# A new step order for two interleaved sequences, and 26 bf16 products of ones at TensorE's start

**Trace summary.** One profiled execution on the slowest core, in us unless ns is written; L12 is line 12 of the kernel. 1 busy time (PEld: TensorE's weight loads), 2 busy tenths in 40 slices (PEclk: granted clock), 3 DMA queues, 4 the chain that ended last, 5 costly groups with the idle time before them and its releaser, 6 DMA issues. The chain is left out here.

```text
span 329.3 us, 4245 instructions; the slowest of 8 cores (323.5 to 329.3 us)
## 1 busy us (share of the span) xinstructions
PE 272.7 (83%) x1420; PEld 188.1 (57%) x1420; DVE 256.6 (78%) x397; ACT 187.0 (57%) x434; POOL 224.7 (68%) x135
## 2 busy tenths in 40 slices
PE   2995377966988899787779969979768998999995
PEld 1331223433544456446548658969446787789793
DVE  4445999999689989999965389893648999789532
ACT  2479889989596897375133753226057014616563
POOL 2304468774898999999954988915742983689395
PEclk9997599979799999999999986999959999999999
DMA  5903003211222131220000000000000000000002
GB/s 130 248 2 108 25 32 84 77 64 32 76 85 100 61 86 48 64 82 17 0 0 2 1 0 2 0 0 3 0 0 2 0 0 3 0 3 0 3 0 64
DMA packets 8341, 12.37 MB, mean 38 GB/s; under 512 B 950, under 2 KB 3638, under 8 KB 8192
## 3 DMA queue, kind: packets, MB, share of 16 engines
q1 hardware_dynamic: 8320, 12.11, 12.2%
HBM read 11.52 MB, written 0.59 MB: 37 GB/s over the span
## 5 line engine op out<-in xcount | busy, mean ns | idle before, releaser
L650 POOL TENSOR_TENSOR weighed<-hs,c_sb 128x1024 f32<-128x1024 f32 x32 | 76.9, 2412 | 17.3 <-DVE hs L845 10.6
L1248 PE MATMUL bank<-q_arena,early 128*128 128x128 f32 (+2 forms) x446 | 85.0, 344 | 3.8 <-POOL q_arena L546 2.3
L845 DVE TENSOR_TENSOR_SCAN hs<-d_a,bank 128x1024 f32<-128x1024 f32 x32 | 72.7, 2280 | 4.9 <-PE bank L1371 2.2
L1248 PEld LDWEIGHTS bank<-q_arena,early 128*128 128x128 f32 x446 | 63.3, 195 | 17.3 <-issue 6.0
L1248 PE MATMUL bank<-weighed,early 128*128 128x512 f32 x116 | 58.0, 628 | 7.7 <-POOL weighed L650 5.7
L1124 ACT ACTIVATE d_a<-q_arena,middle 128x511 f32<-128x511 f32 x64 | 42.2, 711 | 20.7 <-DVE hs L845 20.7
L1248 PEld LDWEIGHTS bank<-late,q_arena 128*128 128x128 f32 x388 | 48.1, 197 | 6.1 <-issue 2.1
L1248 PE MATMUL bank<-late,q_arena 128*128 128x128 f32 (+1 forms) x388 | 50.0, 281 | 1.6 <-DVE q_arena L891 1.2
L1248 PEld LDWEIGHTS bank<-weighed,early 128*128 128x128 f32 x116 | 20.7, 193 | 29.1 <-issue 18.3
L692 POOL TENSOR_TENSOR q_arena<-q_arena 128x512 f32<-128x512 f32 x22 | 27.9, 1269 | 8.4 <-DVE q_arena L1010 6.3
L1142 ACT ACTIVATE b_u<-q_arena 128x256 f32<-128x256 f32 x80 | 33.2, 494 | 0.0
(11 more groups left out here) (165 smaller groups left out, 405.1 us busy)
## 6 DMA issues: line engine op xcount, KB each, us to landing
c_sb<-c_rows SPq DMA_DIRECT2D x32, 256.0 KB, 3.1
late<-in_late SPq DMA_DIRECT2D x1, 1061.0 KB
q_xin<-in_x SPq DMA_DIRECT2D x2, 256.0 KB, 5.8
out<-q_xa SPq DMA_DIRECT2D x4, 128.0 KB, 1.9
rows<-in_rows SPq DMA_DIRECT2D x1, 336.0 KB, 9.4
early<-in_early SPq DMA_DIRECT2D x1, 325.0 KB, 4.7
middle<-in_middle SPq DMA_DIRECT2D x1, 273.0 KB, 7.0
conv_in_w<-in_conv_w SPq DMA_DIRECT2D x1, 256.0 KB, 6.8
```

The costliest lines, as they stand in the source:

```text
L650: pool.tensor_tensor(weighed[:, k % 2, :, :], hs[:, k % 2, :, :], c_sb[:, k % C_SLOTS, None, :].broadcast_to([P, HALVES, TOK]), ALU.mult) \
L845: dve.tensor_tensor_scan(hs[:, k % 2, :, :].rearrange("p h t -> p (h t)"), d_a[:, k % 2, :, :].rearrange("p h t -> p (h t)"), input_of(g). ...
L1248: return pe.matmul(out, lhsT, rhs, start=start, stop=stop)
```

**Old kernel.**

| what | us |
| --- | --- |
| median of three runs | 330.95 (330.88 to 332.02) |
| profiled execution, its own time | 331.16 |
| span of its slowest core (cores: 323.5 to 329.3) | 329.3 |
| PE busy in the span | 272.7 (83%) |
| DVE busy | 256.6 (78%) |
| POOL busy | 224.7 (68%) |
| ACT busy | 187.0 (57%) |

**Reference program.**

```python
# x: 16 sequences x 512 tokens x 128, float32
x = x + mamba(layernorm(x))             # "m"
x = x + ffn(layernorm(x))               # "a"
x = x + linear_attention(layernorm(x))  # "l"; its own result is y = x + out, layer-normed
x = x + ffn(layernorm(x))               # "c", the same weights as "a"

# mamba: 256 inner channels, 16 states
h = exp(dt * A) * h + dt * B_t * x_t    # over 512 tokens, per channel and state
y_t = sum(h * C_t, states) + Dp * xc    # then times silu(z), projected back to 128

# ffn: attention of the 16 heads of one token among each other, then 8 experts
h = rmsnorm(x)
q = h @ Wq;  k, v = split((h @ Wdown) @ Wup)
att = softmax(q_heads @ k_heads.T / sqrt(8))   # 16 x 16 for each token
x = x + (att @ v) @ Wo
h2 = rmsnorm(x)
gate = softmax(h2 @ Wg)
return x + sum_e gate[e] * (h2 @ We[e])
```

**Patch.** All four strings get another order, and some pieces another engine. On the whole, POOL goes from 22 to 17 `share` pieces, from 10 to 9 `pv` pieces and from 3 to 1 `y` pieces; DVE goes from 9 to 10 `score`, from 7 to 9 `sum`, from 6 to 7 `pv` and from 12 to 8 `gated` pieces; the others go to PE or ACT. The `ones` tile is filled first on DVE, and TensorE multiplies it with itself 26 times before it waits for the first weights. The semaphore of `ones` is now raised twice: after `ones` and after the other fills that were covered by it.

```diff
 VECTOR_PLAN = """
-m0.norm m0.taps m0.weights m1.norm m0.taps1 m0.xc:0 m0.xc:1 m0.rows m0.bc m0.z:0 m0.z:1 m0.bc_low m0.s:0 m0.s:1
-m0.dt:0 m0.dt:1 m0.u:0 m0.u:1 m0.bx:0 m0.scan:0 m0.bx:1 m0.scan:1 m1.xc:0 m0.bx:2 m0.scan:2 m1.xc:1 m0.scan:3 m1.z:0
...
-m1.scan:7 a0.qk:1 m1.scan:8 a0.qk:2 m1.scan:9 m1.bx:10 a0.shift:0 m1.scan:10 a0.score:1 a0.shift:1 m1.scan:11
-a0.score:2 a0.shift:2 a0.score:3 a0.shift:3 m1.scan:12 a0.pv:2 m1.bx:13 m1.scan:13 a0.sum:1 a0.sum:3 a0.total a0.o
-m1.scan:14 m1.scan:15 m1.gate a0.norm2 a0.logits a0.gate a0.gated:0 a1.norm a0.gated:3 a0.gated:4 a0.gated:5
-a0.gated:7 a0.y:0 a0.y:1 l0.norm a1.qk:0 a1.score:0 a1.shift:0 a1.qk:1 a1.score:1 a1.shift:1 a1.shift:2 a1.pv:1
...
+m0.norm m0.taps m1.norm m0.taps1 m0.rows m0.weights m0.xc:0 m0.xc:1 m0.bc m1.xc:0 m0.z:0 m0.z:1 m0.s:0 m0.s:1
+m0.bc_low m1.xc:1 m1.z:0 m0.dt:0 m0.dt:1 m0.u:0 m0.u:1 m0.bx:0 m1.z:1 m0.scan:0 m0.bx:1 m0.scan:1 m0.bx:2 m0.scan:2
...
+m1.bx:7 m1.scan:7 m1.scan:8 m1.scan:9 m1.bx:10 m1.scan:10 m1.scan:11 m1.scan:12 m1.bx:13 m1.scan:13 a0.qk:0 a0.qk:1
+a0.score:0 a0.shift:0 m1.scan:14 m1.scan:15 a0.score:1 a0.shift:1 a0.score:2 a0.shift:2 m1.gate a0.score:3 a0.shift:3
+a0.pv:1 a0.pv:3 a1.norm a0.sum:1 a0.sum:2 a0.total a0.o a0.norm2 a0.logits a0.gate a1.qk:0 a1.score:0 a1.shift:0
+a1.score:1 a1.shift:1 a1.qk:3 a1.pv:0 a1.shift:2 a1.score:3 a1.shift:3 a0.y:0 a0.y:1 a1.total l0.norm a1.pv:3 a1.sum:1
...
@@ VectorE
+            dve.memset(ones[:, :], 1.0).then_inc(s_ones.sem, 1)
             for s in seqs:
                 dve.memset(s.m_nT[:, 0:CONV - 1], 0.0)
                 dve.memset(s.dt_lo[96:P, :], 1.0)
                 dve.memset(s.latT[LAT:LAT + 1, :], 1.0)
             for h in range(HALVES):
-                dve.memset(d_a[:, :, h, 0:1], 0.0)
+                ins = dve.memset(d_a[:, :, h, 0:1], 0.0)
+            ins.then_inc(s_ones.sem, 1)
...
-            dve.memset(ones[:, :], 1.0).then_inc(s_ones.sem, 1)
@@ ScalarE
-                    act.wait_ge(s_ones.sem, 1)
+                    act.wait_ge(s_ones.sem, 2)
@@ TensorE
-            pe.wait_ge(s_early.sem, 16)
             pe.wait_ge(s_ones.sem, 1)
...
-            for _ in range(2):
-                mm(bank[:, bx_bank, :], ident, in_w[:, 0:TOK])
+            for _ in range(26):
+                mm(bank[:, bx_bank, :], ones[:, 0:P], ones[:, :])
+            pe.wait_ge(s_early.sem, 16)
+            pe.wait_ge(s_ones.sem, 2)
```

More of the change, by code:

```diff
@@ L41 @@
 POOL_PLAN = """
[L42 to L46, removed]
@@ L47 @@
-a1.share:7 l1.xb l1.rstd l0.out_rstd c0.rstd c0.rstd_ln c0.qk:2 c0.qk:3 c0.pv:0 c0.pv:1 l1.out_rstd c1.rstd c1.rstd_ln
-c1.qk:1 c1.qk:2 c0.rstd2 c1.pv:0 c1.pv:1 c0.xx1 c0.share:0 c0.share:1 c0.share:2 c0.share:3 c1.xx1 c1.rstd2 c0.share:4
-c0.share:5 c0.share:7 c1.share:0 c1.share:1 c1.share:3 c1.share:5 c1.share:7
+m0.rstd m1.rstd m0.pick m1.taps:0 m1.taps:1 m0.w:0 m0.w:1 m0.w:2 m0.w:3 m0.w:4 m0.w:5 m0.w:6 m0.w:7 m0.w:8 m0.w:9
+m0.w:10 m0.w:11 m0.w:12 m0.w:13 m1.u:1 m0.w:14 m0.w:15 m1.w:0 m1.w:1 m1.y:0 m1.w:2 m1.w:3 m1.w:4 m1.w:5 a0.rstd m1.w:6
@@ new lines @@
+m1.w:7 m1.w:8 m1.w:9 m1.w:10 m1.w:11 a0.rstd_ln a0.qk:2 m1.w:12 m1.w:13 m1.w:14 m1.w:15 a0.qk:3 a0.pv:0 a0.pv:2
+a1.rstd a1.rstd_ln a0.xx1 a0.rstd2 a1.qk:1 a1.qk:2 a0.share:2 a0.share:3 a0.share:4 a1.pv:1 a1.pv:2 l0.xb l0.rstd
+a1.rstd2 a1.xx1 a1.share:0 a1.share:1 a1.share:2 a1.share:3 a1.share:5 a1.share:7 l1.xb l1.rstd l0.out_rstd c0.rstd
+c0.rstd_ln c0.qk:2 c0.qk:3 c0.pv:0 c0.pv:1 l1.out_rstd c1.rstd c1.rstd_ln c1.qk:2 c1.qk:3 c0.rstd2 c1.pv:0 c1.pv:1
+c1.pv:3 c0.xx1 c0.share:3 c0.share:5 c1.rstd2 c0.share:7 c1.xx1 c1.share:0 c1.share:1 c1.share:2 c1.share:3 c1.share:5
@@ L50 @@
 """
 VECTOR_PLAN = """
-m0.norm m0.taps m0.weights m1.norm m0.taps1 m0.xc:0 m0.xc:1 m0.rows m0.bc m0.z:0 m0.z:1 m0.bc_low m0.s:0 m0.s:1
-m0.dt:0 m0.dt:1 m0.u:0 m0.u:1 m0.bx:0 m0.scan:0 m0.bx:1 m0.scan:1 m1.xc:0 m0.bx:2 m0.scan:2 m1.xc:1 m0.scan:3 m1.z:0
-m0.scan:4 m0.bx:5 m0.scan:5 m0.rows_low m1.z:1 m0.scan:6 m1.bc m0.scan:7 m0.bx:8 m0.scan:8 m1.s:0 m1.s:1 m0.scan:9
-m1.dt:0 m1.u:0 m1.dt:1 m0.scan:10 m0.bx:11 m0.scan:11 m0.scan:12 m0.scan:13 m0.bx:14 m0.scan:14 m1.bc_low m0.scan:15
-m1.scan:0 m1.bx:1 m1.scan:1 m0.gate m1.scan:2 m1.scan:3 a0.norm m1.bx:4 m1.scan:4 m1.scan:5 m1.scan:6 m1.bx:7
@@ L57 @@
-m1.scan:7 a0.qk:1 m1.scan:8 a0.qk:2 m1.scan:9 m1.bx:10 a0.shift:0 m1.scan:10 a0.score:1 a0.shift:1 m1.scan:11
-a0.score:2 a0.shift:2 a0.score:3 a0.shift:3 m1.scan:12 a0.pv:2 m1.bx:13 m1.scan:13 a0.sum:1 a0.sum:3 a0.total a0.o
-m1.scan:14 m1.scan:15 m1.gate a0.norm2 a0.logits a0.gate a0.gated:0 a1.norm a0.gated:3 a0.gated:4 a0.gated:5
-a0.gated:7 a0.y:0 a0.y:1 l0.norm a1.qk:0 a1.score:0 a1.shift:0 a1.qk:1 a1.score:1 a1.shift:1 a1.shift:2 a1.pv:1
-a1.shift:3 a1.total a1.sum:1 l0.k l0.q a1.sum:3 a1.o l0.k_rstd l0.v a1.norm2 a1.logits a1.gate a1.gated:0 a1.gated:5
@@ new lines @@
+m0.bc_low m1.xc:1 m1.z:0 m0.dt:0 m0.dt:1 m0.u:0 m0.u:1 m0.bx:0 m1.z:1 m0.scan:0 m0.bx:1 m0.scan:1 m0.bx:2 m0.scan:2
+m0.scan:3 m1.bc m0.scan:4 m1.s:0 m0.bx:5 m0.scan:5 m0.scan:6 m0.scan:7 m0.bx:8 m0.scan:8 m1.bc_low m0.scan:9
+m0.scan:10 m0.bx:11 m0.scan:11 m1.dt:0 m0.scan:12 m1.s:1 m0.scan:13 m0.bx:14 m1.dt:1 m1.u:0 m0.scan:14 m0.rows_low
+m0.scan:15 m1.scan:0 m1.bx:1 m1.scan:1 m0.gate m1.scan:2 m1.scan:3 m1.bx:4 a0.norm m1.scan:4 m1.scan:5 m1.scan:6
+m1.bx:7 m1.scan:7 m1.scan:8 m1.scan:9 m1.bx:10 m1.scan:10 m1.scan:11 m1.scan:12 m1.bx:13 m1.scan:13 a0.qk:0 a0.qk:1
@@ new lines @@
+a0.score:0 a0.shift:0 m1.scan:14 m1.scan:15 a0.score:1 a0.shift:1 a0.score:2 a0.shift:2 m1.gate a0.score:3 a0.shift:3
+a0.pv:1 a0.pv:3 a1.norm a0.sum:1 a0.sum:2 a0.total a0.o a0.norm2 a0.logits a0.gate a1.qk:0 a1.score:0 a1.shift:0
+a1.score:1 a1.shift:1 a1.qk:3 a1.pv:0 a1.shift:2 a1.score:3 a1.shift:3 a0.y:0 a0.y:1 a1.total l0.norm a1.pv:3 a1.sum:1
+a1.sum:3 a1.o l0.k l0.q l0.k_rstd a1.norm2 a1.logits a1.gate a1.gated:0 a1.gated:1 a1.gated:2 l0.v l0.kv a1.gated:7
+a1.y:0 a1.y:1 l1.norm l0.out l0.xl c0.norm l1.k l1.k_rstd l1.q l1.v c0.qk:0 c0.qk:1 l1.kv c0.shift:0 c0.score:1
@@ L67 @@
+c0.shift:1 c0.shift:2 c0.pv:2 l1.out l1.xl c0.shift:3 c1.norm c0.pv:3 c0.sum:2 c0.sum:3 c0.total c0.o c1.qk:0 c1.qk:1
+c1.score:1 c1.shift:0 c0.norm2 c1.shift:1 c1.score:3 c0.logits c0.gate c1.shift:2 c1.shift:3 c1.sum:0 c1.total c1.pv:2
+c1.sum:2 c1.sum:3 c1.o c1.norm2 c1.logits c1.gate c1.gated:0 c1.gated:1 c1.gated:3 c0.y:0 c0.y:1 c1.gated:7 c1.y:0
+c1.y:1
 """
 SCALAR_PLAN = """
-m0.nrm m0.nT m0.tap m0.rates m0.rows_hi m1.nrm m0.conv:0 m1.nT m0.conv:1 m0.z:0 m1.tap:0 m0.dt_low m0.bc m0.z:1
@@ L70 @@
[L70 to L83, removed]
+m0.nrm m0.nT m0.tap m1.nrm m0.rows_hi m1.nT m0.conv:0 m0.conv:1 m1.tap:0 m1.tap:1 m0.dt_low m0.bc m0.z:0 m0.z:1
@@ new lines @@
+m1.conv:0 m0.abs:0 m0.bc_mid m0.abs:1 m0.exp:0 m1.z:0 m0.exp:1 m1.conv:1 m0.s2:0 m0.s2:1 m0.rates m0.decay:0 m1.z:1
+m0.bt m1.dt_low m0.ut:0 m0.ut:1 m0.decay:1 m0.decay:2 m1.bc m0.bu:3 m0.decay:3 m1.abs:0 m0.bu:4 m1.exp:0 m0.decay:4
+m0.decay:5 m0.bu:6 m0.decay:6 m0.bu:7 m0.bu:9 m0.decay:7 m1.bc_mid m0.decay:8 m0.bu:10 m0.decay:9 m0.rows_mid
+m0.decay:10 m1.s2:0 m0.decay:11 m0.bu:12 m0.bu:13 m1.abs:1 m0.decay:12 m0.decay:13 m1.exp:1 m0.decay:14 m1.s2:1
+m0.decay:15 m0.bu:15 m1.bt m1.ut:0 m1.ut:1 m1.bu:0 m1.decay:0 m1.decay:1 m1.bu:2 m1.bu:3 m1.decay:2 m1.bu:5 m1.decay:3
@@ new lines @@
+m1.bu:6 m0.xa m1.decay:4 m1.decay:5 m1.bu:8 m1.decay:6 m1.decay:7 m1.bu:9 m1.decay:8 a0.scaled m0.gains a0.hT
+m1.decay:9 m1.decay:10 m1.bu:11 m1.bu:12 m1.decay:11 m1.decay:12 m1.decay:13 m1.bu:14 a0.lat a0.q a0.k a0.nrm
+m1.decay:14 m1.bu:15 m1.decay:15 a0.prob:0 a0.prob:1 a0.prob:2 a0.v a0.prob:3 m1.xa a1.scaled a1.nrm a1.hT a0.oT
+a1.lat a0.x1 a0.squares a0.x1T a1.q a1.k a0.gate a1.v a0.gated:0 a0.gated:1 a0.gated:2 a0.gated:3 a0.gated:4 a1.prob:0
+a1.prob:1 a0.gated:5 a0.gated:6 a0.gated:7 a1.prob:2 a1.prob:3 l0.nrm l0.nT l0.k_exp l0.q_exp a1.oT l0.k_sq a1.x1
@@ new lines @@
+a1.squares a1.x1T a1.gate a1.gated:3 a1.gated:4 a1.gated:5 a1.gated:6 l0.kvo l1.nrm l1.nT c0.scaled l1.k_exp l1.q_exp
+l1.k_sq c0.hT c0.nrm c0.lat c0.q c0.k c0.v c0.prob:0 c0.prob:1 l1.kvo c0.prob:2 c0.prob:3 c1.scaled c1.nrm c1.hT
+c1.lat c1.q c1.k c0.oT c1.v c0.x1 c0.squares c0.x1T c1.prob:0 c1.prob:1 c0.gate c0.gated:0 c1.prob:2 c1.prob:3
+c0.gated:1 c0.gated:2 c0.gated:3 c0.gated:4 c0.gated:5 c1.oT c0.gated:6 c1.x1 c1.squares c1.x1T c0.gated:7 c1.gate
+c1.gated:2 c1.gated:4 c1.gated:5 c1.gated:6
@@ L84 @@
 """
 TENSOR_PLAN = """
[L86 to L100, removed]
@@ L101 @@
-c1.share:4 c1.share:6
+m0.turn m0.bias:0 m0.xi m0.conv:0 m1.turn m1.xi:0 m1.xi:1 m0.xp m0.z:0 m0.z:1 m0.dt:0 m0.dt:1 m1.z:0 m1.z:1 m1.xp
+m0.b:0 m0.bt m0.ut:0 m0.ut:1 m0.b:1 m0.skip m1.dt:0 m0.b:2 m0.y:0 m0.but:3 m0.y:1 m0.but:4 m0.b:5 m0.y:2 m0.y:3
+m0.but:6 m0.y:4 m0.but:7 m0.b:8 m0.y:5 m0.y:6 m0.but:9 m0.but:10 m0.y:7 m0.b:11 m0.y:8 m1.dt:1 m0.but:12 m0.y:9
+m0.y:10 m0.but:13 m0.y:11 m0.b:14 m0.y:12 m0.y:13 m1.bt m1.ut:0 m1.ut:1 m0.but:15 m1.skip m1.but:0 m1.b:1 m0.y:14
```

(12 more changed lines are left out.)

**Estimate beforehand.** From 160 to 245 us it saw no engine full, two sequences taking turns in one long chain, and the gain limited by TensorE. Sum: 331 − 5 (this stretch) − 1.5 (start) = 324.5 us, range 316 to 334.

**Effect.** The kernel now needs 1.5% less time.

| what | before | after |
| --- | --- | --- |
| median | 331.32 us (4 runs) | 326.99 us (4 runs, 326.54 to 327.40) |
| ratio, 95% interval | | 0.9853 [0.983, 0.9876] |
| span of the profiled execution's slowest core | 329.3 us | 325.2 us |
| spans of the other cores | 323.5 to 329.3 | 322.0 to 324.9 |

The change made the kernel 1.5% faster by the ratio on record, and 4.3 us (1.3%) by the medians. The forecast was 324.5 us in a range of 316 to 334. In some executions of the experiments the cores of one die ran longer than those of the other, at a lower clock: the ratios leave these executions out, the medians count all.

The account below looks back on a forecast made before the run.

Parts of the forecast that it names:

- its largest term, 5 us: From 160 to 245 us: TensorE at 0.90 busy in place of 0.84 shortens 85 us to 79.3, counted as 5 us.
- a stretch that it counted at nothing: From 31 to about 160 us: VectorE hardly pauses, reordering alone buys little; no term in the sum.
- Sequence 1 comes forward by 15 us and sequence 0 falls back by 6, worth 5 us at the end.: Around m1's last scans and a0's attention: m1 gains 15 us, a0 loses 6, 5 us counted off.
- what stands behind the last scan: On VectorE: two sums, the total, o, one value product and two scores, about 2.3 us each.
- The gain is limited by TensorE, which goes from 0.84 to 0.90 busy between 160 and 245 us.: From 160 to 245 us: TensorE's work stays nearly equal, so 85 us become 79.3; 5 us counted.
- The new deal is neutral, as it falls where VectorE has slack.: Pieces moved between engines: VectorE gets about 6 us more, GpSimd gives up pieces; neutral where VectorE has slack.
- Reordering buys little from 31 to 160 us, where VectorE hardly pauses.: From 31 to about 160 us: VectorE has hardly a pause, so reordering alone buys little; no size given.
- The warm start is worth 1.5 us of the 4 that TensorE gains.: At the start: 26 products bring TensorE's upper level up to 4 us sooner; VectorE's new order leaves 1.5 us.
- the forecast's start term: At the kernel's start: 1.5 us off the time, from TensorE reaching its upper level sooner.
- The way to the other side: Both sequences want one engine at once; a0's 6 us and VectorE's added 6 us give 335 us; slower: chance 0.24.

Follow-up runs that it names:

- the first comparison: The whole change, unedited, against the kernel before: median 326.99 us against 331.32, ratio 0.9853; all 32 cores at the upper clock, mean span 323.7 us.

**Why the prediction held, and where its steps failed.**

The change saved 4.0 us of span on the mean of the eight cores (327.47 to 323.44); the time fell by 1.5%, the forecast was 2.0%. The main cause is the new order together with the new deal of the a layers between m0's gate and l1's normalization: sequence 1 now takes 127.96 us for this stretch and took 129.96, which is half of the gain. With the new plans from m1's fifth scan on alone, on the start and order of before, the kernel took 330.85 us against 332.46 beside it, ratio 0.994, and this stretch 128.3 us. Of the other half, 1.6 us are waits of VectorE between the first scan and m0's gate (3.64 to 2.01 us), 0.3 lie behind l1's normalization, and the start itself gives 0.1 (the first scan begins 2.65 us later, but with 2.77 us of later work already done). So it is partly luck that the sum came near: its largest term, 5 us, measured 2.0, and a stretch that it counted at nothing gave 1.6.

Cores differ in the granted clock of TensorE, as a mean over the span: below, the upper clock is 0.93 and more, the lower 0.86 to 0.90.

*Sequence 1 comes forward by 15 us and sequence 0 falls back by 6, worth 5 us at the end.* The move was right, its worth was sized too high. m1's gate came 14.9 us sooner after m0's, and a0's total 9.8 us later (160.8 to 170.6 us). But of the 14.9 us, 12.9 were given back between m1's gate and l1's normalization (60.7 us before, 73.7 after). A likely reason is that a1 there shares the engines with a0, which before had gone ahead; no run separates it. So 2.0 us are left. The step also counted short what stands behind the last scan: by the new string of VectorE it is three scores and two products of values, not two and one. The loss of sequence 0 cost nothing that can be seen: l0 was 12.7 us later at its normalization, and l0's end stood behind l1's normalization on VectorE before as well.

*The gain is limited by TensorE, which goes from 0.84 to 0.90 busy between 160 and 245 us.* This step failed. TensorE was busy 69.4 of 85 us after, 0.82. What filled up was VectorE (58.3 to 61.8 us) and ScalarE (30.6 to 39.9). That the chain of each sequence through all engines sets the pace there, and not TensorE's load, fits these numbers; it was not tested by itself.

*The new deal is neutral, as it falls where VectorE has slack.* This failed for the a layers. Their new deal put into the old order made the kernel 4.8% slower (348.5 us): VectorE stood still for 11.2 us while ScalarE gated a0's experts. The new order with the old deal made it 4.6% slower (348.1 us): GpSimd's products of a0 piled up for 18 us behind m1's weighing, and a0's sums waited 4.0 us for them; this is a part of the loss, the rest was not taken apart. Only both together gained, so neither of them alone is the cause. For the c layers it held: with order and deal of before put back from l1's normalization on, the rest took 93.7 us at the lower clock, no longer than the new order and deal there (94.2 to 94.8).

*Reordering buys little from 31 to 160 us, where VectorE hardly pauses.* The reading held, as VectorE was idle for only 3.6 us from the first scan to m0's gate, but the sum put the stretch at nothing, and it gave 1.6 us of these. From the first scan to m0's gate the time fell by 4.4 us on the mean core (64.58 to 60.18). Of it 2.8 us are work, m1's xc and z pieces, four of about 0.7 us, that now stand ahead of the first scan, which begins 2.7 us later; the rest is waits. The two windows show it, before and after on the slowest core (columns as above):

```profile
60.00:90.00 30.00, 24.16 (x87) 12.36 (x85) 26.93 (x22) 24.63 (x47) 21.43 (x10) 0.89 0.17 56
```

```profile
60.00:90.00 30.00, 25.16 (x90) 12.23 (x88) 28.99 (x20) 26.64 (x51) 22.97 (x10) 1.00 0.32 84
```

VectorE is busy 2.1 us more of the 30, and TensorE's granted clock is 1.00 all through, where before it dropped (0.89 in this window, and below 1 between 65 and 75 us on all eight cores). Kernels with the new order up to m0's gate show no such drop on any core at the upper clock, with the 26 products or without them; those with the old order show it, with the products as well. Whether the drop makes the waits or the waits make the drop was not separated.

How much of this reaches the end is open. With the late plans as changed, the start and early order together are worth 1.5 to 2.6 us at the upper clock (spans of 326.3 without them, 324.8 and 323.7 with them); with the late plans of before only 0.5, on eight cores, and there m0's gate came no sooner (103.4 us on two cores). On cores at the lower clock the stretch from the first scan to m0's gate shrinks as well (60.5 to 61.7 us, with the old order 65.3 to 66.5), but the first scan begins at 42 to 43 us in place of 37.5 to 39, and the gate comes no sooner for certain: at 103.4 to 103.9 us, against 102.9 to 105.0.

*The warm start is worth 1.5 us of the 4 that TensorE gains.* The 4 us are those of the slowest core (the convolution ended at 19.92 before and 15.94 after). Four of the eight cores had it at 15.5 to 16.8 before, without the products; on the mean it ended 2.05 us sooner. None of this is left on VectorE: m0's first xc began as late as before (19.03 and 19.08 us), behind the rows and weights that now stand ahead of it, and m0's first softplus step 1.25 us later, behind m1's first xc. Then the clock dropped in either kernel (to 0.50 from 30 to 35 us on all eight cores). In the span the size was near, for cores at the upper clock: taking the products out of the change cost 1.1 us on these cores (2.2 against the first comparison); put alone into the kernel before they saved 1.6, and m0's gate came 0.7 us sooner. On cores at the lower clock they did nothing, and with them alone the time was 0.6% longer, by three executions. So the forecast's start term is no gain that a user can count on. The share of cores at the lower clock was 45 to 90% in the experiments with the products, and without them 40% for the kernel before, 54 and 63% for two others; whether the products have a part in it stays open.

The way to the other side, a0 behind by 6 us and joined by VectorE's added work, didn't happen: a0 fell behind by 9.8 us, VectorE was 5.3 us busier in the whole span, and the time still fell.

**What to carry to other kernels.**

When two chains share the engines, the lead that one gets by going first can be paid back where it meets the other (here 12.9 of 14.9 us): count what is left at the point where they meet again, not at the step that moved. A deal of the work belongs to its order: order alone and deal alone each cost 5% here, and together they gained. Test a warm start by itself, on all cores and at each clock that occurs: the slowest core's 4 us were 2 on the mean, and its lead on one engine can end at the next engine's queue.

**What the runs showed of the hardware that was not expected.**

In the experiments some cores were held at a granted clock between TensorE's two levels. One execution of the changed kernel shows both, on cores 0 and 2 (windows):

```profile
75.00:105.00 30.00, 29.37 (x92) 14.48 (x92) 28.80 (x21) 25.34 (x51) 22.64 (x10) 0.81 0.24 72
```

```profile
75.00:105.00 30.00, 25.40 (x111) 14.35 (x112) 29.45 (x22) 25.42 (x53) 22.42 (x10) 1.00 0.23 74
```

Core 0 spent the scans at 0.81 and its TensorE was busy 29.4 of 30 us, core 2 at 1.00 and 25.4. In that execution cores 0, 1 and 4 to 7 had means of 0.87 to 0.89, while cores 2 and 3 had 0.95 and 0.96. The clock went by pairs: in all 122 executions of the experiments, both cores of each pair (0 and 1, 2 and 3, 4 and 5, 6 and 7) had their means in the same range (0.90 and more, 0.84 to 0.90, or under 0.84), while in 89 of the 244 cases the two pairs of a die (cores 0 to 3, 4 to 7) did not agree.

The Trainium skill, "TensorE: Matmul & The Clock Gate", Part 1 on the clock gate, tells of a peak-current limit that takes a whole die to 13/16 of the clock once three of its cores run dense matmuls. The value agrees with the 0.81 here; the reach doesn't, since cores 2 and 3 kept the full clock beside cores 0 and 1, and the runs decide.

At this clock the order counts for more: from m0's gate to l1's normalization the old plans take 132.7 to 132.8 us (traces with a changed start or early order) and the new ones 128.4 to 128.7, a gain of 4 us in place of 2, and over the whole span the cores of the changed kernel are 3.2 us shorter (330.2 to 327.0), all of it behind m0's gate.
